# Another order and distance of the stages in the attention rounds of a graph kernel

### Which function is being tuned?

```
for _ in range(DEPTH):                       # DEPTH = 3
    x = _ln(h, norm_w, norm_b)
    s = _ln(x, nin_w, nin_b)
    q, k, v = jnp.split(s @ Wqkv, 3, axis=-1)
    att = q[src] * k[dst] * scale            # elementwise
    mx = jax.ops.segment_max(att, dst, num_segments=N)
    e = jnp.exp(att - mx[dst])
    z = jax.ops.segment_sum(e, dst, num_segments=N)
    x = jax.ops.segment_sum(v[src] * (e / z[dst]), dst, num_segments=N)
    y = _ln(x, no_w, no_b)
    y = jax.nn.gelu(y @ W1 + b1, approximate=False) @ W2 + b2
    h = y + h
```

### What was edited?

The lists of DVE, ACT and PE get another order and, for some stages, another lag; the lag of the scatter on POOL goes from 5 to 6; `first` goes from 8 to 6. The bodies and the buffers stay as they are. DVE's list has six drains where it had eight. The written-out part before the loop has six slots, the loop turns seven times per round as before, and two more full slots are written out behind it.

```
@@ -469,7 +469,7 @@
         ma, mb, ra, rb, ps_hid = (two(n) for n in "ma mb ra rb ps_hid".split())
         gathered, scattered = (two(n) for n in "gathered scattered".split())
         xs, xd, ks, r, rz, rc, sq = (t[n] for n in "xs xd ks r rz rc sq".split())
-        first, turns = 8, 6
+        first, turns = 6, 6
         tiles = range(TILES)
         rows_of = lambda m: [tile(hs[m % 3], j) for j in tiles] + [tile(hd[m], j) for j in tiles]
         xd_rows = [tile(xd, j) for j in tiles]
@@ -515,7 +515,8 @@
                             in_=tile(new[k], j), in_offset=None, bounds_check=2 * NP - 1,
                             oob_is_err=False).then_inc(scattered[k], DMA)
 
-                run_slots(pool, EDGE_CHUNKS, EDGE_CHUNKS, [(0, gather), (5, scatter)], turns)
+                run_slots(pool, EDGE_CHUNKS, EDGE_CHUNKS, [
+                (0, gather), (6, scatter)], turns)
                 for k in range(2):
                     pool.wait_ge(scattered[k], (base + EDGE_CHUNKS) * (DMA * TILES // 2))
 
@@ -632,11 +633,11 @@
                     v.tensor_tensor(new[k][:, :], t["ps_y"][:, :], hd[m][:, :], ALU.add).then_inc(t["new_ready"], 1)
 
                 run_slots(v, EDGE_CHUNKS, first, [
-                    (1, add_bias), (None, v.drain), (1, spread_2), (1, scale_s), (None, v.drain), (1, moments_2),
-                    (3, norm_3), (0, add_lc), (2, weigh_v), (2, sum_e), (None, v.drain), (0, spread_1),
-                    (None, v.drain), (0, moments_1), (2, sum_ve), (1, normed_s), (None, v.drain), (2, softmax_out),
-                    (4, new_rows), (0, weigh), (1, products), (None, v.drain), (1, max_before), (None, v.drain),
-                    (1, above_max), (None, v.drain), (1, arguments)], turns)
+                (1, spread_2), (None, v.drain), (1, moments_2), (2, arguments), (3, norm_3), (0, add_lc),
+                (2, weigh_v), (None, v.drain), (2, sum_e), (2, sum_ve), (0, spread_1), (None, v.drain),
+                (0, moments_1), (None, v.drain), (2, softmax_out), (1, normed_s), (0, weigh), (0, scale_s),
+                (4, new_rows), (1, products), (None, v.drain), (1, max_before), (0, add_bias), (None, v.drain),
+                (1, above_max)], turns)
 
                 v.tensor_tensor(w["lc4"][:, :], w["lc4"][:, :], w["c4"][:, :], ALU.add)
                 v.tensor_tensor(w["neg_col"][:, :], w["neg_col"][:, :], w["c_col"][:, :], ALU.subtract)
@@ -735,10 +736,9 @@
                      .then_inc(t["y_ready"], 1)
 
                 run_slots(a, EDGE_CHUNKS, first, [
-                    (1, rstd_2), (1, s_to_sbuf), (1, scale_2), (1, squares_s), (2, inverse_z), (1, d_to_sbuf),
-                    (1, rstd_of_s), (0, rstd_1), (3, gelu_table), (3, gelu(0)), (1, scaled_k), (3, gelu(1)),
-                    (3, gelu(2)), (2, squares), (3, gelu(3)), (3, exp_table), (2, rstd_3), (3, y_to_sbuf),
-                    (1, exps)], turns)
+                (0, rstd_1), (3, gelu_table), (3, gelu(0)), (1, scaled_k), (3, gelu(1)), (2, squares),
+                (0, s_to_sbuf), (3, gelu(2)), (3, gelu(3)), (3, exp_table), (2, rstd_3), (0, rstd_2), (1, exps),
+                (0, squares_s), (0, scale_2), (3, y_to_sbuf), (1, inverse_z), (0, d_to_sbuf), (0, rstd_of_s)], turns)
 
         @block.tensor
         def _(pe):
@@ -838,9 +838,9 @@
                     last.then_inc(t["y_done"], 1)
 
                 run_slots(pe, EDGE_CHUNKS, first, [
-                    (1, s_to_cols), (1, weigh_s), (3, up(0)), (1, d_to_cols), (1, variance_s), (1, project_k),
-                    (3, up(1)), (1, project_q), (2, centred), (3, up(2)), (3, down(0)), (3, up(3)), (2, variance),
-                    (3, down(1)), (3, down(2)), (3, down(3)), (1, project_v), (3, y_to_rows)], turns)
+                (4, down(3)), (3, up(0)), (1, variance_s), (1, d_to_cols), (4, y_to_rows), (3, up(1)),
+                (1, project_k), (2, centred), (1, project_q), (3, up(2)), (0, s_to_cols), (3, up(3)),
+                (2, variance), (1, project_v), (3, down(0)), (3, down(1)), (0, weigh_s), (3, down(2))], turns)
 
 
 def close_rounds(nc, w, inp, tables, x1_tab, x2_tab):
```

### What did one profiled run look like?

How to read it: one execution, slowest core, us unless ns; L and a number is a source line. 1 busy time by engine, 2 the same in 40 slices (tenths; PEclk the granted TensorE clock), 3 DMA queues, 4 the chain that set the end, 5 groups by cost and what they waited for, 6 DMA issues and landing times. The chain is left out here.

```text
span 5592.3 us, 71142 instructions
## 1 busy us (share of the span) xinstructions
PE 3995.4 (71%) x13492; PEld 2096.8 (37%) x13492; DVE 4663.2 (83%) x15292; ACT 3714.5 (66%) x7167; POOL 3555.7 (64%) x3214
## 2 busy tenths in 40 slices
PE   5106888886888888688888800576777588878887
PEld 5102333332333333233333300344444355545554
DVE  6887999996999999699999856788988699977665
ACT  0566888886888888588888800566766488872222
POOL 0006777775677777577777500577777676767776
PEclk6558999998999999899999955677877799998887
DMA  3781111111111111111111189544444466652221
GB/s 109 239 301 44 37 40 42 41 43 32 32 39 41 41 43 42 29 34 40 39 43 43 32 295 350 198 155 160 162 163 160 141 196 202 202 167 65 63 68 52
DMA packets 259273, 589.93 MB, mean 105 GB/s; under 512 B 71647, under 2 KB 77247, under 8 KB 257701
## 3 DMA queue, kind: packets, MB, share of 16 engines
q1 hardware_dynamic: 156580, 402.19, 21.0%
q0 software_dynamic: 102400, 185.16, 12.1%
HBM read 314.04 MB, written 297.80 MB: 109 GB/s over the span
## 5 line engine op out<-in xcount | busy, mean ns | idle before, releaser
L818 PE MATMUL rounds_ps_hid<-rounds_n,all_w 128*128 128x512 f32 x1200 | 629.8, 608 | 0.0
L513 POOL DMA_INDIRECT h_tables<-rounds_new,rounds_end_high x400 | 430.0, 1075 | 269.2 <-DVE rounds_new L632 152.2
L828 PE MATMUL rounds_ps_y<-rounds_hid,all_w 128*128 128x512 f32 x1200 | 564.8, 593 | 0.0
L503 POOL DMA_INDIRECT rounds_hs<-h_tables,all_src_idx x400 | 473.0, 1182 | 123.5 <-issue 123.2
L503 POOL DMA_INDIRECT rounds_hd<-h_tables,all_dst_idx x400 | 450.1, 1125 | 122.0 <-issue 122.0
L728 ACT ACTIVATE rounds_hid<-rounds_ps_hid,all_b 128x512 f32<-128x512 f32 x600 | 412.3, 688 | 155.7 <-PE rounds_ps_hid L818 153.6
L962 POOL DMA_INDIRECT gat_gs<-x_table,all_src_idx x200 | 230.8, 1154 | 369.8 <-POOLq L849 305.7
L755 PE MATMUL rounds_ps_x<-all_ident,rounds_xs 128*128 128x128 f32 x600 | 95.2, 283 | 405.0 <-DVE rounds_xs L538 405.0
L818 PEld LDWEIGHTS rounds_ps_hid<-rounds_n,all_w 128*128 128x128 f32 x1200 | 233.9, 196 | 296.9 <-issue 258.6
L828 PEld LDWEIGHTS rounds_ps_y<-rounds_hid,all_w 128*128 128x128 f32 x1200 | 228.3, 190 | 287.6 <-issue 285.6
L1212 PE MATMUL gat_ps_t<-all_ident,gat_xn 128*128 128x128 f32 x392 | 76.2, 360 | 324.3 <-ACT gat_xn L135 324.3
(11 more groups left out here) (300 smaller groups left out, 13213.9 us busy)
## 6 DMA issues: line engine op xcount, KB each, us to landing
h_tables<-start_y SPq DMA_DIRECT2D x196, 256.0 KB, 2.4
layer_xe<-edges SPq DMA_DIRECT2D x100, 256.0 KB, 4.0
start_x_ring<-in_x SPq DMA_DIRECT2D x98, 256.0 KB, 2.8
close_x<-in_x SPq DMA_DIRECT2D x49, 512.0 KB, 5.5
close_h<-h_tables SPq DMA_DIRECT2D x49, 512.0 KB, 5.9
x_table<-close_a SPq DMA_DIRECT2D x49, 512.0 KB, 3.0
x_table<-close_b SPq DMA_DIRECT2D x49, 512.0 KB, 4.4
gat_x<-x_table SPq DMA_DIRECT2D x49, 512.0 KB, 5.0
```

Source lines behind the costliest of these rows:

```text
L503: pool.indirect_dma_start(out=tile(rows, j), out_offset=None, in_=tables[:, :], in_offset=AX(ap=tile(idx, c * TILES + j, 1), axis=0)).then ...
L513: pool.indirect_dma_start(out=tables[:, :], out_offset=AX(ap=tile(end, c * TILES + j, 1), axis=0), in_=tile(new[k], j), in_offset=None, bo ...
L818: pe.matmul(ps_hid[j % 2][:, :], tile(w["w1"], j), n3[m % 2][:, :], start=True, stop=True)\
L828: last = pe.matmul(t["ps_y"][:, :], tile(w["w2"], j), tile(hid[m % 2], j, CHUNK), start=j == 0, stop=j == HC - 1)
```

### How fast was the old version?

| | before |
|---|---|
| time, median of 3 runs | 5602.51 us (5602.22 to 5602.9) |
| the profiled execution | 5594.13 us, span 5592.3 us |
| DVE busy | 4663.2 us (83%) |
| PE busy | 3995.4 us (71%) |
| ACT busy | 3714.5 us (66%) |
| POOL busy | 3555.7 us (64%) |

### Faster or slower?

New time over old: 0.9844, so faster.

The changed kernel takes 5515.26 us (median of 4 runs, 5512.27 to 5520.79) where the kernel before took 5602.7 us in the same runs: a ratio of 0.9844, 95% interval 0.9827 to 0.9861, or 87 us less.

The account below looks back on a forecast made before the run. VectorE was taken to set the pace in the rounds, with GpSimd nearly a second bound. Drains 51 plus round ends 15 minus turns 27 gave 39 us less: 5563 us, between 5525 and 5605.

Parts of the forecast that it names:

- The drains: VectorE's list in each slot: six drains instead of eight, 0.17 us each, save 0.34 us in each of 150 slots, 51 us.
- The turns of the loop: ScalarE and PE turn at another point of VectorE's slot: 1 to 1.5 us more waiting at each of 21 turns, about 27 us lost.
- The ends of the rounds: Last chunk of a round: bias and scaling one slot earlier and ScalarE's order save 5 us, 15 us over three rounds.
- GpSimd as a second bound: GpSimd's twelve DMA instructions per slot take 17.2 us, so the mean slot can't fall below that; steady gain at most some 0.5 us.
- ScalarE late by 0.6 us in every slot: Exponentials, reciprocal and scaled keys come late within their slot: 90 us lost against 66 gained, 5627 us; slower at all had 0.14.

### Why was the prediction wrong?

The measured 5515 us lie below the predicted range of 5525 to 5605 us. The direction was right; of a gain of 87 us 39 were forecast.

**What set the time, stated outright.** VectorE paces the rounds, before and after: of 600 us inside a round it is busy 557 and 568. A slot of its loop without a turn, the jump back to the loop's start, went from 17.19 to 16.92 us since its list has two drains fewer: 34 us over the 129 such slots counted. With VectorE's new list and the old lists of ScalarE and TensorE the slot was the same 16.92 us. With two drains put back into the changed kernel it was 17.5 us and the kernel took 5588 or 5598 us by where they stood; that is more than the two drains removed had cost, since other instructions grew longer too. The rest comes where the prediction had put a loss or little: 25 us at the turns of the loop and 21 us at the starts and ends of the rounds. Of the four parts the drains are the largest.

**The drains: 51 us forecast.** The prediction priced a drain at 0.17 us and two fewer at 0.34 us a slot, and the mechanism was right. As medians from start to next start the eight drains cost 1.41 us a slot and the six 1.06, 0.35 us less as predicted. But the slot fell by 0.27 us only; the scan of the running maximum, for one, takes 1.33 us in the loop instead of 1.28. Over 150 slots the 0.27 us are 40 us.

**The turns of the loop: 27 us lost forecast, 25 us gained.** This is the step that failed. The prediction said that ScalarE and TensorE, turning their loops at another point of the slot than VectorE, would make it wait 1 to 1.5 us more at each of 21 turns. The loop makes seven passes a round, and seven passes have six turns between them, so there are 18 in three rounds; and the turns of ScalarE and TensorE cost nothing that the trace shows. In the changed kernel, from the timeline of all engines at one turn (the last stages of a pass and the first of the next, on TensorE in one merged line):

```profile
1543.52 1.88 PE L828 MATMUL rounds_ps_y<-rounds_hid,all_w 128*128 128x512 f32 x4
...
1552.64 0.63 ACT L687 ACTIVATE rounds_rs<-rounds_rs 128x512 f32<-128x512 f32 x1
...
1553.60 0.30 ACT L122 ACTIVATE rounds_lv<-rounds_ma,all_eps_col 128x8 f32<-128x8 f32 x1 [0.33 <-DVE rounds_ma L107]
```

TensorE runs from the last stage of its list, down(2), into the first, down(3), without a gap, and ScalarE idles 0.33 us, for VectorE, as it does at this stage in slots without a turn (33 such waits, 11 us in all, in 600 us). Only VectorE breaks off, for 2.3 to 2.6 us, in either kernel. The Trainium skill, Advanced Engine Details and Errata, section Control Flow Timing, gives 51 ns for a branch and 108 ns for one with a comparison; the break in this trace is some 20 times the larger of them. By these figures the branch alone would not make it; what does, no run here separates.

What differed was the aftermath. In the kernel before, the first stage of TensorE's list waited on rows that VectorE delivers right after its break. TensorE fell idle, its granted clock went from 1.00 to 0.50 at all 18 turns, and VectorE waited a second time in the same slot, by 0.3 to 1.8 us at 16 of them (14.6 us in all), and 0.46 us more at the reciprocal at each turn (8.3 us). These 22.9 us are most of the 25 us. When two extra matmuls kept TensorE at work there, the clock stayed at 1.00, the wait of 0.3 to 1.8 us vanished at every turn, and the kernel before took 14 us less. In the changed kernel the matmuls of an older chunk lie there; the clock fell at 6 turns only, and neither wait occurs even at those, so the clock is not all: VectorE's scaled rows and TensorE's transposes of them now come a slot earlier. With VectorE's new list and the old lists of ScalarE and TensorE, which leave those transposes at the start of the next slot, the clock fell at 11 turns and VectorE waited again at each of the 11, by 0.6 to 1.8 us. What the 0.46 us at the reciprocal come from stayed open: they remained when the clock was held up, stood in the first slot of every pass, and were gone when all slots were written out without a loop. The prediction read the 0.5 us per slot that turns cost before, but took it for the break alone and did not ask why TensorE's clock stood at 0.98 in that stretch.

**The ends of the rounds: 15 us forecast, 10.6 us measured there, and 10.5 us at the starts that were not forecast.** The prediction expected shorter ends since bias and scaling come a slot earlier and ScalarE's order suits a chunk that is alone. The reason was half right. VectorE's part of it does not shorten the end by itself: with VectorE's new list and the old ones of ScalarE and TensorE the three ends took 174 us, more than the 169.9 of before. They became 159.3 us only with the new lists of ScalarE and TensorE as well. Which stage of these lists does it was not tried.

**GpSimd as a second bound at 17.2 us a slot.** The prediction held that the mean slot can't fall below that. Right in kind, 0.2 to 0.4 us too high in size, and of no effect on the sum. In the changed kernel GpSimd's twelve instructions take 16.8 us a slot (1.10 us and 0.3 us before each), and the mean slot with its turns is 17.3 us. With all slots written out GpSimd had 1.4 us of waiting left in 600 and the slot was 17.01 us.

**ScalarE late by 0.6 us in every slot,** the prediction's strongest way to a slower kernel, did not happen: between 1560 and 2160 us VectorE's groups for the exponentials, the reciprocal and the scaled keys show no wait for ScalarE.

### What carries over to other kernels?

On the engine that paces a pipeline, count the explicit drains of a slot and let independent stages stand between writer and reader, so that one drain serves several pairs; price a drain from start to next start, not by the idle time that the profile lists, and by its place, in the loop and not ahead of it. At a turn of a loop, look beyond the break itself: which engine starves next, whether its clock falls, and whether the way back to the pacing engine lies in the same slot. Here work put where the starved engine would idle kept its clock up, and stages moved a slot ahead removed the second wait even where the clock fell. What a list gains in the middle of the loop says little about its starts and ends.

### What did the runs show of the hardware?

- A break of 2.3 to 2.6 us on VectorE at each turn of a loop of six slots (288 counted instructions), none to be seen on ScalarE or TensorE. With all slots written out it is gone: the kernel before then took 5532.5 us, 1.3% less, although VectorE then has 54 slots of code in place of 18. The Trainium skill, Advanced Engine Details and Errata, section ISA Cache, states an instruction cache of 32 KB for an engine and 128 KB for TensorE. TensorE's showing no break would fit that; that the cache makes VectorE's break is not shown, as neither the size of the loop nor ScalarE's lack of a break was looked into.
- The same break of VectorE let TensorE's clock fall from 1.00 to 0.50 at 18 of 18 turns in the kernel before, at 6 in the changed one and at none with two matmuls in the gap; the fall lasted 3.4 or 6.8 us. In the kernel before the second wait was 1.6 to 1.8 us behind the long falls and 0 to 0.5 us behind the short ones; in the changed kernel it was below 0.25 us behind either.
- Drains of 0.13 to 0.18 us, but 0.27 to 0.28 us at two places at which the trace shows idle time by "issue" behind them. At both the 0.1 us more stands in the slots of a loop alone: ahead of the scan of the maximum it is 0.92 to 0.95 us from start to start in the loop and 0.83 to 0.85 us in the slots written out ahead of it.
- Instructions of VectorE that lengthen without any wait: eight aggregations from 0.64 us to between 0.73 and 0.87 us in every other slot when two drains were added, and a 128x512 tensor_scalar from 430 to 571 ns when GpSimd had no slack. The cause is open.
